# A two-layer transformer on one core: clustering order, table order, and a token-major second product in the experts

### What is the reference?

```python
hsh = (einsum('bhsd,de->bhse', q, R) > 0)            # 16 bits per token and head
def step(_, cent):                                   # 25 clusters, 10 iterations
    dist = jnp.sum(jnp.abs(data[:, None, :] - cent[None, :, :]), axis=-1)
    lab = jnp.argmin(dist, axis=1)
    oh = (lab[:, None] == jnp.arange(n_clusters)[None, :])
    cnt = oh.sum(0)
    new = oh.T @ data / jnp.maximum(cnt, 1)[:, None]
    return jnp.where((cnt > 0)[:, None], new, cent)
...
centroids = einsum('bhsc,bhsd->bhcd', oh, q) / maximum(cnt, 1)
cs = softmax(einsum('bhcd,bhkd->bhck', centroids, k) * scale)
top_vals, top_idx = jax.lax.top_k(cs, 32)
mass = top_vals.sum(-1)
# a token takes its cluster's row of cs, but its own softmax * mass on the top 32 keys
...
# experts (8 of hidden size 256), every expert on every token, weighted by a gate
# that is zero for the tokens an expert does not take:
# x + sum_e gate[:, e] * (gelu(x @ W1[e]) @ W2[e])
```

### What was edited?

In `kmeans` a part of the table has 48 rows (3 parts of 16 patterns) and is written once, not twice; two heads' parts stand at rows 0 and 64 of `wt`, which is zeroed once per batch by GpSimd, so 112 rows are used. The turning is 32 matmuls into float32, not 16 transposes. The second pair of lanes is computed first and has its own event. `steps` has four buffers, and the sums of a tile are issued four tiles later. In `cluster_tables` the end of a quad's work on VectorE, the table, stands behind the next quad's top 32. In `experts` the hidden activations are the stationary operand of the second product, its output has tokens on the partitions, and the gate is a scalar per partition in the weighted sum; the result is transposed back at the end.

```diff
-ROWS = PARTS * CPAD
+PART_ROWS = PARTS * PATTERNS
+ROWS = 64 + PART_ROWS
+STEP_BUFFERS = 4
...
 # kmeans, TensorE
-                for g in range(QUADS):
-                    for p in range(2):
-                        cols = slice((QUADS * g + 2 * p) * CLUSTERS, (QUADS * g + 2 * p + 2) * CLUSTERS)
-                        for lane in range(LANES):
-                            out = (first_pair(st) if lane < 2 else second_pair(st))[:, cols]
...
-                last.then_inc(s["pairs_ready"], 1)
+                for second, event in ((1, s["second_ready"]), (0, s["first_ready"])):
+                    for g in range(QUADS):
+                        for p in range(2):
+                            cols = slice((QUADS * g + 2 * p) * CLUSTERS, (QUADS * g + 2 * p + 2) * CLUSTERS)
+                            out = (second_pair(st) if second else first_pair(st))[:, cols]
+                            for lane in range(2 * second, 2 * second + 2):
...
+                    last.then_inc(event, 1)
...
-                        last = nc.tensor.transpose(flat(turned_at(half)[:, b]), flat(parts[:, half * 8 + b]), m["identb"][:])
+                        for hh in range(2):
+                            last = nc.tensor.matmul(flat(turned_at(half, hh)[:, b]), flat(parts[:, half * 8 + b]),
+                                                    m["identb"][:].rearrange("p (i q c) -> p q i c", i=2, q=2)[:, hh], start=True, stop=True)
...
+            def iteration(it):
+                for st in range(TILES):
+                    assign(it, st)
+                    if st >= STEP_BUFFERS:
+                        update(it, st - STEP_BUFFERS)
+                for st in range(TILES - STEP_BUFFERS, TILES):
+                    update(it, st)
...
 # kmeans, VectorE
                 dve.wait_ge(s["second_copied"], n + 1)
+                dve.wait_ge(s["first_ready"], n + 1)
...
-                whole, mid = lane_sum, parts[:].rearrange("p b m a c -> p m b a c")
-                twice = [P, QUADS * LANES, 2, PATTERNS]
-                step(nc.vector.tensor_copy(mid[:, 0], whole.unsqueeze(2).broadcast_to(twice)))
...
+                step(nc.vector.tensor_copy(parts[:, :, 0], lane_sum))
+                step(nc.vector.tensor_tensor(rest, lane_sum, parts[:, :, 0], ALU.subtract))
+                step(nc.vector.tensor_copy(parts[:, :, 1], rest))
+                step(nc.vector.tensor_tensor(parts[:, :, 2], rest, parts[:, :, 1], ALU.subtract), s["parts_ready"])
...
 # cluster_tables, VectorE; table(g) holds the lines that stood behind kept_ready
                 step(nc.vector.tensor_scalar(bias[:, g, :], src, m["thr"][:, 0:1], m["outside"][:, 0:1], ALU.is_gt, ALU.mult), s["bias_ready"])
+                if g >= 1:
+                    table(g - 1)
                 dve.wait_ge(s["exp_ready"], g + 1)
...
+            table(QUADS - 1)
...
 # experts
-                for c in range(2):
-                    last = nc.tensor.matmul(ps[:, 3072 + c * 512:3584 + c * 512], m["ew2"][:, e, f, :], hid[:, n % 2, c * 512:(c + 1) * 512],
-                                            start=(n == 0), stop=(n == 2 * EXPERTS - 1))
...
-                    for t in range(TILES):
-                        last = nc.tensor.matmul(ps[:, t * P:(t + 1) * P], gate_c[:, t, e:e + 1].broadcast_to([P, P]), m["ident"][:], start=True, stop=True)
...
+            def down(e):
+                pe.wait_ge(s["gelu_ready"], 2 * e + 2)
+                if e >= 2:
+                    pe.wait_ge(s["mixed_in"], TILES * (e - 1))
+                for t in range(TILES):
+                    for f in range(2):
+                        last = nc.tensor.matmul(down_at(e)[:, t * P:(t + 1) * P], hidden[(2 * e + f) % 4][:, t * P:(t + 1) * P], m["ew2"][:, e, f, :],
+                                                start=(f == 0), stop=(f == 1))
+                last.then_inc(s["down_ready"], 1)
...
+            for e in range(EXPERTS):
+                if e + 1 < EXPERTS:
+                    up(2 * e + 2)
+                    up(2 * e + 3)
+                down(e)
+            pe.wait_ge(s["mixed_in"], TILES * EXPERTS)
+            for t in range(TILES):
+                last = nc.tensor.transpose(ps[:, t * P:(t + 1) * P], mixed[:, t, :], m["ident"][:])
...
-                nc.vector.tensor_tensor(hid[:, n % 2, :], hid[:, n % 2, :], ps[:, 0:1024], ALU.mult).then_inc(s["gated"], 1)
+                    if e == 0:
+                        nc.vector.tensor_scalar(mixed[:, t, :], part, gate, None, ALU.mult).then_inc(s["mixed_in"], 1)
+                    else:
+                        dve.wait_ge(s["mixed_in"], TILES * (e - 1) + t + 1)
+                        nc.vector.scalar_tensor_tensor(out=mixed[:, t, :], in0=part, scalar=gate, in1=mixed[:, t, :], op0=ALU.mult, op1=ALU.add).then_inc(s["mixed_in"], 1)
```

More of the change, by code:

```diff
@@ L102, in load_constants @@
 def load_constants(nc, m, dram):
-    plain = ["ident", "m16", "m4", "own", "thr", "outside", "restart",
+    plain = ["ident", "m16", "m4", "thr", "outside", "restart",
              "number", "same_expert", "earlier_chunk",
@@ L255, in kmeans @@
     x01, ohp, steps, oh, xsT = m["x01"], m["ohp"], m["steps"], m["oh"], m["xsT"]
-    both, wt, parts = m["both"], m["wt"], m["parts"]
+    both, wt = m["both"], m["wt"]
+    parts = flat(m["y"][:])[:, 512:896].bitcast(BF16).rearrange("p (b m a) -> p b m a", b=QUADS * LANES, m=PARTS)
     dist, second = (m[n][:, 0:2 * SC].rearrange("p (b c) -> p b c", b=2) for n in ("t1", "t2"))
@@ L268, in kmeans, with turned_at @@
     firsts = ps[:, 2048:2048 + QUADS * BITS]
-    def turned_at(half):
-        return ps[0:ROWS, 2560 + half * 512:3072 + half * 512].bitcast(BF16).rearrange("p (b i c) -> p b i c", b=8, i=QUADS)
-    with phase(nc, "km", "first_set first_turned pairs_ready second_copied dist_ready prefix_ready steps_ready oh_ready updated "
+    def turned_at(half, hh):
+        return ps[64 * hh:64 * hh + PART_ROWS, 2560 + half * 512:3072 + half * 512].rearrange("p (b i c) -> p b i c", b=8, i=2)
+    with phase(nc, "km", "first_set first_turned first_ready second_ready wt_zeroed second_copied dist_ready prefix_ready steps_ready oh_ready updated "
                          "cent_step tab_step spare_ready parts_ready turned wt_act wt_dve queries_out keys_out zeroed") as (block, s):
@@ L287, in assign @@
                     pe.wait_ge(s["wt_dve"], it + 1)
+                    if isinstance(it, int) and it == 0:
+                        pe.wait_ge(s["wt_zeroed"], 1)
                 if not (isinstance(it, int) and it == 0 and st < 2):
                     pe.wait_ge(s["dist_ready"], it * TILES + st - 1)
-                for g in range(QUADS):
-                    for p in range(2):
-                        cols = slice((QUADS * g + 2 * p) * CLUSTERS, (QUADS * g + 2 * p + 2) * CLUSTERS)
-                        for lane in range(LANES):
-                            out = (first_pair(st) if lane < 2 else second_pair(st))[:, cols]
-                            last = nc.tensor.matmul(out, ohp[:, (2 * g + p) * LANES + lane, st * P:(st + 1) * P], wt[:, g * LANES + lane, 2 * p:2 * p + 2, :],
-                                                    start=(lane % 2 == 0), stop=(lane % 2 == 1))
-                last.then_inc(s["pairs_ready"], 1)
+                for second, event in ((1, s["second_ready"]), (0, s["first_ready"])):
[4 more added lines that the diff above has]
+                            for lane in range(2 * second, 2 * second + 2):
+                                last = nc.tensor.matmul(out, ohp[:, (2 * g + p) * LANES + lane, st * P:(st + 1) * P], wt[:, g * LANES + lane, 2 * p:2 * p + 2, :],
+                                                        start=(lane % 2 == 0), stop=(lane % 2 == 1))
+                    last.then_inc(event, 1)
             def update(it, st):
@@ L320, in _ @@
             turn(1)
[L321 to L326, removed]
+            def iteration(it):
[5 more added lines that the diff above has]
+                    update(it, st)
+            iteration(0)
             with nc.tensor.Fori(0, KM_ITERS - 1) as it:
                 turn(it + 2)
[L329 to L334, removed]
+                iteration(it + 1)
             turn(KM_ITERS + 1)
@@ L350, in step_function @@
                 dve.wait_ge(s["prefix_ready"], n + 1)
-                if not (isinstance(it, int) and it == 0 and st < 2):
-                    dve.wait_ge(s["oh_ready"], n - 1)
-                nc.vector.tensor_tensor(steps[:, st % 2, :, 1:CLUSTERS + 1], pm[:, st % 2], pm[:, st % 2, :, CLUSTERS - 1:CLUSTERS].broadcast_to([P, HEADS, CLUSTERS]),
+                if not (isinstance(it, int) and it == 0 and st < STEP_BUFFERS):
+                    dve.wait_ge(s["oh_ready"], n + 1 - STEP_BUFFERS)
+                nc.vector.tensor_tensor(steps[:, st % STEP_BUFFERS, :, 1:CLUSTERS + 1], pm[:, st % 2], pm[:, st % 2, :, CLUSTERS - 1:CLUSTERS].broadcast_to([P, HEADS, CLUSTERS]),
```

(110 more changed lines are left out.)

### Where does the old version spend its time?

How to read it: one execution, slowest core, us unless ns; L and a number is a source line. 1 busy time by engine, 2 the same in 40 slices (tenths; PEclk the granted TensorE clock), 3 DMA queues, 4 the chain that set the end, 5 groups by cost and what they waited for, 6 DMA issues and landing times. The chain is left out here.

```text
span 4963.1 us, 74392 instructions
## 1 busy us (share of the span) xinstructions
PE 3368.3 (68%) x29632; PEld 1696.6 (34%) x29636; DVE 3049.4 (61%) x4545; ACT 1596.2 (32%) x2860; POOL 491.4 (10%) x356
## 2 busy tenths in 40 slices
PE   4455696445597545498544488178877978887797
PEld 2443223444223444223444223142342234224223
DVE  6766674776684766684766675437525823752582
ACT  2111273111173211164211155015521731452273
POOL 0331000332000233000233000000000000000000
PEclk7555697555597555598655589588986988898798
DMA  1000100000100000010000010101001000100100
GB/s 42 0 0 13 30 27 31 1 0 11 32 27 5 26 0 0 30 37 8 26 0 0 17 39 14 34 11 45 10 5 45 20 4 7 48 10 5 45 20 5
DMA packets 68832, 90.92 MB, mean 18 GB/s; under 512 B 16592, under 2 KB 50000, under 8 KB 68112
## 3 DMA queue, kind: packets, MB, share of 16 engines
q1 hardware_dynamic: 68624, 88.07, 5.5%
HBM read 52.08 MB, written 35.65 MB: 18 GB/s over the span
## 5 line engine op out<-in xcount | busy, mean ns | idle before, releaser
L737 DVE TENSOR_REDUCE neg<-ps 128x1 bf16<-128x1024 f32 x1024 | 1210.4, 1219 | 297.6 <-PE ps L673 297.6
L456 POOL TENSOR_TENSOR oh<-steps 128x400 bf16<-128x400 bf16 x352 | 491.2, 1395 | 2252.9 <-DVE steps L353 2252.9
L723 ACT ACTIVATE probs_again<-ps 128x512 f32<-128x512 f32 x1024 | 530.5, 603 | 435.9 <-PE ps L685 435.4
L723 ACT ACTIVATE probs<-ps 128x512 f32<-128x512 f32 x1024 | 530.2, 603 | 358.1 <-PE ps L685 357.6
L295 PE MATMUL ps<-wt,ohp 96*128 96x50 bf16 x11264 | 519.4, 218 | 52.9 <-DVE wt L412 42.3
L295 PEld LDWEIGHTS ps<-wt,ohp 96*128 96x128 bf16 x11264 | 484.8, 119 | 70.6 <-issue 46.0
L673 PE MATMUL ps<-ka,qa_again 72*128 72x512 bf16 x1024 | 345.9, 423 | 112.0 <-DMA ka<-k_rows 99.9
L673 PE MATMUL ps<-ka,qa 97*128 97x512 bf16 x1024 | 344.5, 422 | 66.8 <-DMA ka<-bias_rows 54.7
L444 ACT ACTIVATE t<-ps 128x400 f32<-128x400 f32 x352 | 177.2, 503 | 651.9 <-PE ps L295 651.9
L362 DVE TENSOR_TENSOR_SCAN yT<-restart,t 128x400 f32<-128x400 f32 x352 | 345.6, 982 | 1.5
L346 DVE TENSOR_TENSOR t<-ps,t 128x400 f32<-128x400 f32 x352 | 199.2, 566 | 228.3 <-ACT t L444 226.7
(11 more groups left out here) (283 smaller groups left out, 3627.5 us busy)
## 6 DMA issues: line engine op xcount, KB each, us to landing
k_rows<-k_parts SPq DMA_DIRECT2D x24, 768.0 KB, 5.5
ka<-k_rows SPq DMA_DIRECT2D x96, 192.0 KB
qa<-q_rows SPq DMA_DIRECT2D x96, 96.0 KB
qa_again<-q_rows SPq DMA_DIRECT2D x96, 96.0 KB
q_rows<-q_parts SPq DMA_DIRECT2D x8, 768.0 KB, 3.3
oht_rows<-oht SPq DMA_DIRECT2D x4, 1024.0 KB, 3.8
bias_rows<-bias SPq DMA_DIRECT2D x16, 256.0 KB, 2.3
qa<-oht_rows SPq DMA_DIRECT2D x32, 100.0 KB
```

What stands on the lines that cost most here:

```text
L456: nc.gpsimd.tensor_tensor(oh[:, st, :, 0:CLUSTERS], steps[:, st % 2, :, 1:CLUSTERS + 1], steps[:, st % 2, :, 0:CLUSTERS], ALU.subtract).th ...
L723: nc.scalar.activation(probs[:, step % 2, i, :], chunk_at(n), ACT.Exp, scale=SCALE).then_inc(s["exp_ready"], 1)
L737: nc.vector.tensor_reduce(neg[:, sub % 2, j:j + 1], unit_at(u), AX.X, ALU.max, negate=True).then_inc(s["units_read"], 1)
```

### How long did it take before?

| what | before |
|---|---|
| median of 3 runs | 4966.93 us (4963.4 to 4967.73) |
| the profiled execution | 4965.16 us, span 4963.1 us |
| PE busy | 3368.3 us (68%) |
| PEld busy | 1696.6 us (34%) |
| DVE busy | 3049.4 us (61%) |
| ACT busy | 1596.2 us (32%) |
| POOL busy | 491.4 us (10%) |
| granted TensorE clock, mean | 0.725 of full speed |

### What happened to the run time?

Run time went down by 5.8%.

| what | before | after |
|---|---|---|
| median | 4967.1 us | 4674.23 us (4674.08 to 4686.08) |
| ratio, 95% interval | | 0.9418 (0.9401 to 0.9434) |
| span of the profiled execution | 4963.1 us | 4672.4 us |
| PE / DVE / ACT / POOL busy | 3368.3 / 3049.4 / 1596.2 / 491.4 us | 3205.1 / 3041.5 / 1595.0 / 497.1 us |
| granted TensorE clock, mean | 0.725 | 0.761 |

A forecast was written before the change was run, and what follows sets the result against it. The prediction took a starved VectorE to bound the clustering and TensorE the experts. Savings of 150 (clustering), 83 (cluster tables) and 40 us (experts) made 273 of 4967 us: 4695 us, 8 times in 10 between 4655 and 4750.

The forecast's parts named there:

- Three stalls of 1.04 us in each of forty iterations go.: Clustering's tile loop: VectorE's add no longer idles at tiles 3, 5 and 7, saving 3.1 us per iteration.
- The second pair first saves 0.5 us at the start of each iteration.: Clustering, iteration start: ScalarE's 0.50 us copy runs under the first pair's matmuls, saving 0.5 us.
- The halved parts save perhaps 0.3 us, the extra wait takes some back, and the turning is even.: Clustering's table: halved parts save perhaps 0.3 us, partly lost to an extra wait per tile; 48-row turning changes nothing.
- The tables: 6.17 and 0.78 us filled in three of four quads, 83 us.: Cluster tables: next quad's top-32 or the deferred table fills VectorE's waits for base product and exponentials, saving 83 us.
- The experts: TensorE's gate spread goes, the second product costs as much as before, 40 us net.: Experts: dropping the gate's spread saves 14 us a batch, less about 4 us for last sums and turning back.
- A slower outcome, 4990 us.: Token-major product and turning pay full unhidden weight loads, GpSimd sets the tile's pace: some 4990 us; slower chance 0.02.

### Why was the prediction right, and where a term was off?

The prediction said 273 us less: 150 in the clustering, 83 in the cluster tables, 40 in the experts. The kernel took 293 us less (4967.1 to 4674.2 us). So near a sum is in part luck: the clustering gave some 36 us more than its term, and the experts some 14 us less in the end. The main cause is the clustering, 185.8 us of the trace's 290.7, and in it the order of TensorE's instructions. With the matmuls that sum up the centroids issued four tiles late instead of two, and nothing else changed, the kernel took 4826.2 us against 4964.2, and VectorE's idle time ahead of its adds fell from 228.3 to 101.8 us.

- *Three stalls of 1.04 us in each of forty iterations go.* Right, and so is the cause that was named, TensorE's order: the tile loop fell from 20.80 to 17.75 us, and later adds followed each other at 1.98 us without idle time. The step that failed is what was said to take the wait away, namely four step buffers. With two buffers and the late sums the 3.05 us came all the same, and with four buffers and the sums two tiles late three stalls were back. With two buffers and the late sums GpSimd was done with a buffer 1.7 us before VectorE wrote to it again; the wait was in TensorE's queue, ahead of distance matmuls that did not need it.
- *The second pair first saves 0.5 us at the start of each iteration.* Right: 2.34 us of idle time ahead of the first add became 1.88 us, and with the first pair computed first again, the kernel took 4698.8 us, 25 us more, with the clustering 18.9 us longer in its trace. What was not seen is that this and the late sums overlap. With the second pair first, but the sums two tiles late, each stall is 0.57 us, and the kernel took 4735.1 us, only 61 us more than the full change.
- *The halved parts save perhaps 0.3 us, the extra wait takes some back, and the turning is even.* This is the term that was mis-sized. The parts' four operations were worth 0.54 us and the turning, with the copies behind it, 0.50 us: 1.04 us an iteration in 44 iterations, 46 us. The extra wait cost nothing that shows. The turning itself took 1.05 us for 32 matmuls where 16 transposes had taken 1.94 us, both at a granted clock of 0.50; VectorE's two copies of its result took 1.16 us instead of 0.77 us. With only the table's new layout (48-row parts written once, heads at rows 0 and 64) in the kernel before, the kernel took 4904.8 us, 59 us less. So the clustering gave 186 us and not 150.
- *The tables: 6.17 and 0.78 us filled in three of four quads, 83 us.* Right: 80.2 us. The waits became 0 and 0.18 us, the last quad of a batch kept its 6.17 us and the first its 0.78 us. This part was not run by itself; its size is read from the two traces.
- *The experts: TensorE's gate spread goes, the second product costs as much as before, 40 us net.* Right for the stage: 8.65 us an expert became 7.00, and with the store ahead of it the stage gave 42.2 us. The failed step is that nothing behind the stage was looked at: the term of 40 us net puts what the next stage pays at nothing. The two layer norms behind the experts took 23.9 us a batch instead of 20, 15.7 us in all, and with the new experts alone the kernel took 4938.6 us, 26 us less. TensorE stood idle for 2.25 us behind the last products, worked 1.09 us at the turning back and stood idle for another 1.99 us, of which only the 1.99 us had been there before. The granted clock was 0.50 over the next 7 us where it had been 0.94 (before, it fell to 0.58 only in the 7 us behind those), and the norm's first four matmuls took 3.75 us where they had taken 1.95. By the Trainium skill, "TensorE: Matmul & The Clock Gate", Part 1, the clock has two states and falls to the lower one when the engine has been idle; the trace agrees, with 0.50, which is 1.2 GHz, in that stretch, and 1.00, which is 2.4 GHz, over the last 48 us of matmuls before the idle time.
- *A slower outcome, 4990 us.* It asked for weight loads that are not hidden in the experts' token-major product and in the turning, and for GpSimd as the one that sets the pace of the clustering's tiles. Neither was so: 32 matmul instructions of that product took 3.73 us with their loads beneath them, the turning's 32 took 1.05 us in all, and GpSimd stood idle 0.51 us between tiles.

A rise of the clock is not the main cause of the gain. Its mean in the clustering rose from 0.50 to about 0.61, but the late sums alone brought their 3.05 us an iteration at 0.50. After the change VectorE's pace was 1.98 us a tile both where a tile's 32 distance matmuls took 0.98 us and where they took 1.51 us. Two groups of the slower kind in the kernel after, 1.98 us apart, both set off by VectorE:

```profile
153.95 1.51 PE L301 MATMUL ps<-wt,ohp 112*128 112x50 bf16 x32 [0.38 <-DVE t L353]
...
155.93 1.51 PE L301 MATMUL ps<-wt,ohp 112*128 112x50 bf16 x32 [0.25 <-DVE t L353]
```

The clock may stand behind some 13 us with the table's new layout alone and the old order: 59 us came where 46 were counted, and three stalls of 1.04 us had become five of 0.52 to 0.54 us in an iteration where the clock stood high at the first of them. The 138 us of the late sums alone are 16 us above what 3.05 us in each of forty iterations come to, and no trace shows where those lie.

The windows for the clock behind the experts, before and then after (length, busy us of PE, PEld, DVE, ACT, POOL, granted clock, DMA share, GB/s):

```profile
3304.00:3311.00 7.00, 5.46 (x31) 4.27 (x32) 1.94 (x5) 2.74 (x4) 0.00 (x0) 0.94 0.00 0
```

```profile
3023.00:3030.00 7.00, 6.23 (x18) 4.16 (x18) 1.42 (x3) 2.48 (x3) 0.00 (x0) 0.50 0.01 2
```

### What carries over to other kernels?

TensorE took its matmuls here in the order of the program, also when the first of them had to wait and those behind it did not. So work that waits for a slow helper belongs behind everything that does not. Look at which instruction stands at the head of the queue when the bottleneck idles, and issue the waiting one later: here a few lines, without more buffers, were worth 138 us. Stalls behind one late producer are not additive: after one link of the chain is shortened, measure the others again. And when a stage gets a serial tail with little matmul work, add to its bill what the next stage pays for TensorE's lower clock, here 3.9 us a batch.

### What did the runs show of the hardware that was not expected?

- Turning the same 2048 columns took 1.94 us as 16 transposes with 96 rows out and 1.05 us as 32 plain matmuls with 48 rows and 64 columns out that alternate between partitions 0 and 64, both at the lower clock; not alternating, 1.30 us. The Trainium skill, "TensorEngine Tiling (Array Packing)", Key Properties, has tiles of the array load weights and multiply in parallel. The 0.25 us of the alternation agree with that; the rest no run here explains.
- GpSimd's subtraction of 128x400 bf16 took 1.47 us while VectorE worked and 0.86 us at the end of an iteration, where VectorE had nothing to do. VectorE's `is_equal` took 0.56 us where it came just ahead of GpSimd and 0.69 to 1.04 us where they overlapped. The Trainium skill, "GPSIMD Engine Reference", Specifications, says that the two share their SBUF interfaces; the trace shows both slowed. VectorE's part grew as the stalls went: `is_equal` went from 228.1 to 253.5 us in all, while a tile without a stall took 1.97 us before and 1.98 us after. GpSimd's two durations in the kernel after, with VectorE at work and with VectorE idle:

```profile
299.85 1.47 POOL L465 TENSOR_TENSOR oh<-steps 128x400 bf16<-128x400 bf16 x1 [0.51 <-DVE steps L360]
...
301.83 0.86 POOL L465 TENSOR_TENSOR oh<-steps 128x400 bf16<-128x400 bf16 x1 [0.51 <-DVE steps L360]
```
